# Scaling the second half of the softmax probabilities on ScalarE, and GpSimd's low parts of the gated block's weights at an earlier place

**Profile.** How to read it: one execution, slowest core, us unless ns; L and a number is a source line. 1 busy time by engine, 2 the same in 40 slices (tenths; PEclk the granted TensorE clock), 3 DMA queues, 4 the chain that set the end, 5 groups by cost and what they waited for, 6 DMA issues and landing times.

```text
span 571.3 us, 9299 instructions
## 1 busy us (share of the span) xinstructions
PE 549.4 (96%) x3013; PEld 458.4 (80%) x3013; DVE 434.8 (76%) x865; ACT 338.4 (59%) x919; POOL 337.8 (59%) x343
## 2 busy tenths in 40 slices
PE   9999999999999999997799999999999999999997
PEld 5778888888778787875688888887888888788886
DVE  3866777787678776867777788879889999964743
ACT  4878655656545654434566666666776665674332
POOL 4440767678666765504677777778788888830100
PEclk9999999999999999997899999999999999999999
DMA  7600464646456574400011111100000000000011
GB/s 251 286 1 10 115 178 130 171 153 176 141 136 195 140 185 153 140 14 11 19 56 47 48 46 47 33 21 9 20 20 21 18 20 20 10 1 1 1 38 37
DMA packets 38855, 44.55 MB, mean 78 GB/s; under 512 B 4668, under 2 KB 29948, under 8 KB 38556
## 3 DMA queue, kind: packets, MB, share of 16 engines
q1 hardware_dynamic: 38364, 44.02, 25.9%
q10 hardware_dynamic: 448, 0.01, 0.0%
HBM read 34.45 MB, written 9.57 MB: 77 GB/s over the span
## 4 chain that ended last, share of the span: by engine, by line
PE 58%; DMA 16%; DVE 12%; SPq 6%; issue 3%; ACT 3%; POOL 1%; DVEq 0%; ACTq 0%; POOLq 0%
DMA turned<-kblk 16%; PE bank L283 16%; PE bank L284 15%; PE bank L285 15%; SPq L388 6%; PE bank L1439 3%; PE bank L1413 3%; DVE smax L1075 2%; DVE qlo L1064 1%; DVE olo L1093 1%; DVE PTlo L1088 1%; PE bank L1260 1%; PE bank L1381 1%; PE bank L1286 1%; PE bank L1228 1%
## 5 line engine op out<-in xcount | busy, mean ns | idle before, releaser
L533 POOL TENSOR_TENSOR Pm<-Pm,prec 128x512 f32<-128x512 f32 x64 | 69.2, 1082 | 48.9 <-DVE nbias L1079 32.7
L757 ACT ACTIVATE Pm<-bank,nbias,qsc 128x256 f32<-128x256 f32 x128 | 71.9, 575 | 40.5 <-DVE nbias L1079 40.5
L690 ACT ACTIVATE hidhi<-hid 128x512 fp32r<-128x512 f32 x48 | 30.4, 633 | 87.4 <-DVE hid L992 85.4
L283 PE MATMUL bank<-XThi,wlo 128*128 128x512 f32 x192 | 74.8, 390 | 0.0
L284 PE MATMUL bank<-XThi,whi 128*128 128x512 f32 x192 | 74.7, 389 | 0.0
L285 PE MATMUL bank<-XTlo,whi 128*128 128x512 f32 x192 | 74.7, 389 | 0.0
L489 POOL TENSOR_TENSOR wlo<-wraw,whi 128x768 fp32r<-128x768 f32 x24 | 45.8, 1912 | 36.4 <-ACT whi L696 35.5
L988 DVE TENSOR_TENSOR act<-act,CE 128x512 f32<-128x512 f32 x48 | 50.6, 1053 | 20.6 <-ACT act L684 20.4
L996 DVE TENSOR_TENSOR hidlo<-hid,hidhi 128x512 fp32r<-128x512 f32 x48 | 48.9, 1019 | 15.2 <-ACT hidhi L690 13.0
L1075 DVE TENSOR_REDUCE smax<-bank 128x2 f32<-128x512 f32 x64 | 43.8, 685 | 12.7 <-PE bank L285 12.6
L1088 DVE TENSOR_TENSOR PTlo<-bank,PThi 128x512 fp32r<-128x512 f32 x64 | 40.9, 679 | 3.6 <-ACT PThi L762 3.6
(11 more groups left out here) (196 smaller groups left out, 1682.1 us busy)
## 6 DMA issues: line engine op xcount, KB each, us to landing
wraw<-in_moe SPq DMA_DIRECT2D x24, 384.0 KB, 7.3
turned<-kblk SPq DMA_DIRECT2D x32, 256.0 KB, 2.2
kraw<-turned SPq DMA_DIRECT2D x128, 64.0 KB, 2.0
wqraw<-in_wq SPq DMA_DIRECT2D x32, 128.0 KB, 2.1
CE<-combine SPq DMA_DIRECT2D x7, 512.0 KB
wo<-in_wo SPq DMA_DIRECT2D x1, 2048.0 KB, 13.6
wff<-in_wff SPq DMA_DIRECT2D x10, 192.0 KB, 2.5
x<-in_x SPq DMA_DIRECT2D x2, 512.0 KB, 7.3
```

What stands on the lines that cost most here:

```text
L283: mm(out, wl_, mhi, start=start, stop=False, skip_group_check=True)
L533: nc.gpsimd.tensor_tensor(pm, pm, prec[par][:, b, :].unsqueeze(2).broadcast_to([P, 2, SEQ]), ALU.mult).then_inc(s_norm, 1)
L757: act_(Pm[par][:, b, i, :], bank[4 + b][:, tile_cols(i, SEQ)], ACT.Exp, bias=nbias[:, b, i:i + 1], scale=qsc[par][:, 2 * b + i:2 * b + i + ...
```

**Starting point.**

| what | before |
|---|---|
| time, median of 3 runs | 572.34 us (570.99 to 575.84) |
| profiled execution: its time, its span | 573.11 us, 571.3 us |
| busy PE, DVE, ACT, POOL (share of span) | 96%, 76%, 59%, 59% |
| busy in 30 us, 330 to 360 us: PE, DVE, ACT, POOL | 30.00, 26.14, 20.32, 22.06 us |
| busy in 30 us, 450 to 480 us: PE, DVE, ACT, POOL | 29.40, 29.22, 18.73, 24.62 us |
| GpSimd's 64 products `Pm<-Pm,prec` | 69.2 us, 1082 ns each |

**Computes.**

```python
# second cross-attention: 16 heads of 128
q = rmsnorm((hidden_states @ Wq).reshape(B, Sq, H, D), gq)
k = rmsnorm((encoder_hidden_states @ Wk).reshape(B, Skv, H, D), gk)
scores = jnp.einsum('bqhd,bkhd->bhqk', q, k) * scale
attn = jax.nn.softmax(scores, axis=-1)
out = jnp.einsum('bhqk,bkhd->bqhd', attn, v)
return out.reshape(B, Sq, H * D) @ Wo
...
# last block
g = jnp.einsum('th,ih->ti', xf, gate_w) * gate_s
u = jnp.einsum('th,ih->ti', xf, up_w) * up_s
hdn = jax.nn.silu(g) * u
out = jnp.einsum('ti,hi->th', hdn, down_w) * down_s
```

**Modification.** ScalarE scales the probabilities of b = 1, in two instructions at the head of its next step, and signals a semaphore of its own (`s_norm1`). GpSimd keeps b = 0. Only in the last step does it still make b = 1. GpSimd's pieces for the gated block now wait for the first bias of the next step themselves, and stand where the product stood.

```diff
@@ softmax_norm (GpSimd)
                 pool.wait_ge(s_recip, 2 * N + b + 1)
-                if b == 1 and not (isinstance(N, int) and N == LAST):
-                    pool.wait_ge(s_bias, 2 * N + 3)
                 pm = Pm[par][:, b]
                 nc.gpsimd.tensor_tensor(pm, pm, prec[par][:, b, :].unsqueeze(2).broadcast_to([P, 2, SEQ]),
-                                        ALU.mult).then_inc(s_norm, 1)
+                                        ALU.mult).then_inc((s_norm, s_norm1)[b], 1)
@@ head_pool (GpSimd)
                     query_scale(N + 1, 1 - par)
-                softmax_norm(N, par, 1)
+                if at == LAST:
+                    softmax_norm(N, par, 1)
+                elif (h == 1 and (2 <= n <= HEADS - 5 or n == HEADS - 4)) or (h == 0 and n >= HEADS - 3):
+                    pool.wait_ge(s_bias, 2 * N + 3)
                 if h == 1 and 2 <= n <= HEADS - 5:
                     pool.wait_ge(ff_hi, n - 1)
@@ ScalarE
+            def probs_scaled(N, par):
+
+                s.wait_ge(s_recip, 2 * N + 2)
+                for i in range(2):
+                    pm = Pm[par][:, 1, i, :]
+                    ins = act_(pm, pm, ACT.Copy, scale=prec[par][:, 1, i:i + 1])
+                ins.then_inc(s_norm1, 1)
+
             def head_act(n, h, par, at):
                 N = n + h * HEADS
+                if at != 0:
+                    probs_scaled(N - 1, 1 - par)
                 if at not in (0, 1):
                     out_high(N - 2)
                 softmax_exp(N, par, 0, at in (0, 1))
@@ probs_T (TensorE)
-                    pe.wait_ge(s_norm, 2 * N + b + 1)
+                    pe.wait_ge((s_norm, s_norm1)[b], N + 1)
```

More of the change, by code:

```diff
@@ L267, in flamingo @@
         scores_mm = sem("scores_mm"); s_max = sem("s_max"); s_bias = sem("s_bias"); s_exp = sem("s_exp")
-        s_recip = sem("s_recip"); s_norm = sem("s_norm"); p_turned = sem("p_turned"); p_hi = sem("p_hi"); p_lo = sem("p_lo")
+        s_recip = sem("s_recip"); s_norm = sem("s_norm"); s_norm1 = sem("s_norm1"); p_turned = sem("p_turned"); p_hi = sem("p_hi"); p_lo = sem("p_lo")
         context_mm = sem("context_mm"); ctxo_hi = sem("ctxo_hi"); ctxo_lo = sem("ctxo_lo"); head_out = sem("head_out")
```

**After the run.** Change in run time: -1.1%.

The changed kernel took 566.68 us (median of 4 runs, 562.23 to 567.91) beside 571.66 us for the kernel before (median of 4 runs, 570.91 to 575.84). The ratio taken over the runs is 0.989, 95% interval 0.984 to 0.994, so faster by 1.1%; the two medians alone are 0.9% apart. The profiled execution took 567.91 us, its span is 566.1 us (before: 573.11 and 571.3 us).

A forecast was written before the change was run, and what follows sets the result against it. The prediction took TensorE to set the pace in plain steps and to wait for VectorE's held work in steps with pieces. Its sum was 572.3 - 3.2 - 0.9 = 568.2 us, between 565.6 and 571.8.

The forecast's parts named there:

- TensorE sets the pace of plain steps: In plain steps TensorE is busy throughout, so taking 1.04 us from GpSimd there gives nothing.
- The hold of the second bias by GpSimd's piece goes away: In piece steps, GpSimd's piece would end near 417.40, before VectorE's second bias, removing a hold of some 0.8 us.
- ScalarE has room: Two added ScalarE instructions, at most 1.1 us a step, fit idle times of 1.10 and 1.05 us around the context's copy.
- The forecast way to a slower end: Late reciprocal, context copy slipping past the first bias, some 0.2 us lost in each of 31 steps: about 576 us.
- 3.2 us of a loss of 4.0 from the ten steps with pieces: Steps 18 to 28 took 4.0 us more than plain ones; 3.2 counted as recovered, as VectorE keeps its extra copies.
- 0.9 us from the three scalings of down-weights: Three steps scaling down-weights have the same hold and should give 0.9 us more, estimated at 0.3 us each.
- The outcome held likeliest: For the whole kernel, a time within 1% of the kernel before, chance 0.75; faster by over 1% had 0.20.

**Why the prediction missed.**

The main cause of the measured gain: GpSimd's work for the last block's weights had run across VectorE's second softmax bias of the next step (a 128x2 operation with two inputs in SBUF) and held it until that work ended, and the change moved the work out of its way. In 14 steps that bias fell from between 0.66 and 1.21 us to at most 0.41, in twelve of them to 0.16 us, and those steps became 6.03 us shorter. Of this, 5.04 us lie between the start of that bias and the start of the query's low part, the VectorE operation behind it for which TensorE waits (21.36 us in the 14 steps together before, 16.32 after). With an idle GpSimd product put back ahead of that work in just those steps, the kernel took 571.05 us again, and with the work moved behind the second bias 571.56 us, beside 572.71 us for the kernel before.

The Trainium skill, in "SBUF — State Buffer", section "Who interferes with whom", states that "a DVE instruction with two SBUF inputs contends with a GpSimd instruction that reads SBUF". The traces agree: before, the bias (two inputs in SBUF), begun at 417.48 us while GpSimd's subtraction of a piece of the weights ran, ended at 418.42 and the subtraction at 418.40.

Point by point:

- *TensorE sets the pace of plain steps, so nothing is gained there.* Right: twelve plain steps took 87.01 us before and 86.98 after, and an idle GpSimd product in all steps without such work left the time at 566.03 us.
- *The hold of the second bias by GpSimd's piece goes away.* Right: the bias takes 0.16 us in all ten steps with a piece, and the two runs just told, in which the hold comes back or falls on the next copy, lose the gain.
- *ScalarE has room.* Right: its two scalings took 0.91 us, and the exponential still started with its bias, after 0.54 us of idle time. The forecast way to a slower end, a copy of the context that slips past the first bias, didn't come about: in a plain step it ended at 370.09 us, and that bias began at 370.44.
- *3.2 us of a loss of 4.0 from the ten steps with pieces, since VectorE keeps its extra copy.* Too small; it was 3.61 us. These steps went all the way to the pace of TensorE: 72.70 us, where the steps with the same matrix work in the first half take 72.66 (before, from 294.28 to 366.94 us). VectorE's copy of 0.34 us cost nothing, since VectorE had idle time in the step: after the change it waited 0.79 us for the scores and 0.43 us for the query in the first of these steps.
- *0.9 us from the three scalings of down-weights, 0.3 us each.* This is a term that failed: it was 1.67 us. The forecast took the hold for the same as that of a piece, but the two larger scalings run for 1.28 us and not 1.01, so the bias was held to 1.21 us; these two steps became 0.62 and 0.61 us shorter. The third, with two smaller scalings, gave 0.44: its bias fell from 0.66 to 0.41 us and the copy of the keys behind it from 0.89 to 0.40. The kernel before in the first of them:

```profile
379.09 1.28 POOL L581 TENSOR_TENSOR wff<-wff,dsB 128x512 f32<-128x512 f32 x1
...
379.17 1.21 DVE L1079 SCALAR_TENSOR_TENSOR nbias<-smax,qsc 128x2 f32<-128x2 f32 x1
```

- *Nothing was counted for the step with the two small pieces.* This is the other term that failed: its bias fell from 0.66 to 0.40 us and the copy of the keys behind it from 0.89 to 0.40 us, and the step became 0.75 us shorter.
- The sum was 4.1 us and should have been 6.0 us. The 1.9 us are 0.41 + 0.77 + 0.75 from these three terms. The time of 566.68 us still lies in the forecast range of 565.6 to 571.8 us. The outcome held likeliest was a change within 1%; the ratio over the runs shows 1.1% faster, with an interval from 0.6% to 1.6%.

The hold itself is longer than its cost: in the first piece step the bias took 0.78 us less (0.94 to 0.16), and the step became 0.25 us shorter (7.43 to 7.18), since VectorE now waits 0.43 us for the query just ahead of its low part, which starts only 0.26 us earlier after the bias (1.46 to 1.20). Where VectorE also has residual or layer-norm work, a step lost up to 0.76 us (the last piece step, 7.95 to 7.19). Only 0.27 us of that lies behind the bias. The rest lies ahead of it, where another operation was held in the kernel before: the copy of the piece's high part took 0.90 us, begun while GpSimd's low part of the query's weights ran, and 0.34 after the change, with GpSimd ahead of it.

```profile
482.73 0.73 POOL L538 TENSOR_TENSOR wqlo<-wqraw,wqhi 128x256 fp32r<-128x256 f32 x1
482.78 0.90 DVE L1130 CAST wfhi<-wff 128x384 fp32r<-128x384 f32 x1
```

A per-step loss is therefore read from the step's length, and only its cause from the held operations.

**What to carry to other kernels.**

An operation on VectorE that takes 0.94 us where its twins take 0.16 can be a wait that the profile books as busy time, as it was here: compare the longest with the median of a group before believing an engine's busy share. Look then at what GpSimd did in those moments; letting GpSimd's work run a microsecond earlier in the step brought the ten steps with pieces down to 72.70 us, where ten steps without any piece take 72.66, and moving it the wrong way (behind the second bias here) lost the gain again. When a mechanism is found in one step, count every step that has it, small ones too, and size each by its own operation, less the time that VectorE would wait anyway ahead of the operation that TensorE needs.

**What was unexpected in the hardware.**

In the run with GpSimd's work moved behind the second bias, the reciprocal (one input of 128x2) was not held: 0.16 us, begun at 418.57 while GpSimd's subtraction of a piece of the weights ran from 418.53. The copy of the keys, begun at 418.65 with that piece still running, was held to 1.17 us. One input alone doesn't decide it: in the kernel before, the addition of a constant to the query's four sums (one input of 128x4) took 0.38 us and ended at 421.89, with GpSimd's subtraction beside it ending at 421.86; after the change, with GpSimd done, it took 0.17 us. The maximum of the scores, whose one input lies in PSUM, ran beside GpSimd at its usual length in the changed kernel: 0.68 us at 415.90 while the piece ran from 415.46 to 416.48. The piece itself took 1.00 to 1.03 us in every run, whether a bias was held or not.

The list of waits shows little of this. For the kernel before, it has one row for TensorE's matmuls from 288 to 567 us (total us, times, longest us):

```profile
PE bank L1413 <- DVE qlo L1064: 3.0, 8, 0.6
```

That is half of the 6.03 us that the steps lost. The row names the query's low part, which was itself late: the held bias, four operations ahead of it on VectorE, is named in that list only as what ScalarE and GpSimd waited for.
